# A mixer's two normalisations per tile, moved from VectorE to ScalarE

## The diff under test

The subtraction of the mean and the multiplication by the reciprocal root, so far one VectorE instruction for each of a tile's four sub-tiles, become one ScalarE activation each, with scale and bias per row. GpSimd makes the bias, minus the mean times the root, with two more instructions. In the order of the states, the first normalisation moves from state 13 to 15, the gain on GpSimd from 14 to 15, and the second statistics and their root from state 2 to 3; the second normalisation moves from state 4 on VectorE to state 7 on ScalarE.

```diff
@@ -627,6 +627,7 @@
         mv = [m.sb(f"mmv{i}", [P, SUB, 2]) for i in range(2)]
         ve = [m.sb(f"mve{i}", [P, SUB]) for i in range(2)]
         rs = [m.sb(f"mrs{i}", [P, SUB]) for i in range(2)]
+        nb = [m.sb(f"mnb{i}", [P, SUB]) for i in range(2)]
         ln = [m.sb(f"mln{i}", [P, SUB, P]) for i in range(2)]
         eps = m.sb("meps", [P, SUB])
         mhalf = m.sb("mmhalf", [P, SUB])
@@ -639,15 +640,15 @@
                  "dt_done softplus_done "
                  "du_ready c_stored c_loaded0 c_loaded1 "
                  "bcast_done dA_ready dbx_ready state_ready hc_ready y_step yb_ready xk_ready "
-                 "out_done bn_done moments_ready var_eps_ready rstd_ready applied "
+                 "out_done bn_done moments_ready var_eps_ready rstd_ready shift_ready applied "
                  "gain_chain x_turned x_stored").split()
         s = {n: m.sem("m_" + n) for n in names}
 
         block = ctx.enter_context(nc.Block())
 
 
-        TAIL = {"stats1": 11, "root1": 11, "apply1": 13, "gain": 14, "stats2": 2, "root2": 2,
-                "apply2": 4, "store": 11, "keep": 2, "gate": 1}
+        TAIL = {"stats1": 11, "root1": 11, "apply1": 15, "gain": 15, "stats2": 3, "root2": 3,
+                "apply2": 7, "store": 11, "keep": 2, "gate": 1}
         PREP_ACT = {"silu": 7, "x40": 8, "mid": 9, "lo": 10, "softplus": 10, "z": 13, "zs": 15}
         PREP_POOL = {"du": 11}
 
@@ -755,8 +756,15 @@
                                         ALU.mult).then_inc(s["hc_ready"], 1)
 
             def root(T, i):
-                pool_rstd(pool, nc, mv[i], ve[i], rs[i], eps, mhalf, s["moments_ready"], s["var_eps_ready"],
-                          s["rstd_ready"], s["applied"], 2 * T + i)
+                k = 2 * T + i
+                pool.wait_ge(s["moments_ready"], k + 1)
+                after(pool, "applied", k - 1)
+                nc.gpsimd.tensor_tensor(ve[i][:, :], mv[i][:, :, 1], eps[:, :], ALU.add).then_inc(s["var_eps_ready"], 1)
+                nc.gpsimd.tensor_scalar(nb[i][:, :], mv[i][:, :, 0], -1.0, None, ALU.mult).then_inc(s["var_eps_ready"], 1)
+                pool.wait_ge(s["var_eps_ready"], 2 * k + 2)
+                nc.gpsimd.tensor_tensor(rs[i][:, :], ve[i][:, :], mhalf[:, :], ALU.pow).then_inc(s["rstd_ready"], 1)
+                pool.wait_ge(s["rstd_ready"], k + 1)
+                nc.gpsimd.tensor_tensor(nb[i][:, :], nb[i][:, :], rs[i][:, :], ALU.mult).then_inc(s["shift_ready"], 1)
 
             def gain(T):
                 x = ln[0][:, :, :]
@@ -1055,6 +1063,18 @@
                 nc.scalar.activation(xk[:, :], XT[:, tile_cols(T)], ACT.Identity, bias=fusb[:, 0:1]
                                      ).then_inc(s["xk_ready"], 1)
 
+            def tail_apply(T, i):
+                src = PI[1][:, :].rearrange("p (j c) -> p j c", j=SUB) if i == 0 else R[:, tile_subs(T), :]
+                act.wait_ge(s["shift_ready"], 2 * T + i + 1)
+                if i == 0:
+                    after(act, "gain_chain", 3 * T)
+                else:
+                    after(act, "x_turned", T)
+                for j in range(SUB):
+                    ins = nc.scalar.activation(ln[i][:, j, :], src[:, j, :], ACT.Identity,
+                                               bias=nb[i][:, j:j + 1], scale=rs[i][:, j:j + 1])
+                ins.then_inc(s["applied"], 1)
+
             def tail_store(T):
                 act.wait_ge(s["x_turned"], T + 1)
                 apart(act)
@@ -1073,6 +1093,10 @@
                 u = 2 * T + d
                 for n in range(S):
                     decay(u, d, n)
+                    if has_prev and d == 0 and n == TAIL["apply1"]:
+                        tail_apply(T - 1, 0)
+                    if has_prev and d == 1 and n == TAIL["apply2"]:
+                        tail_apply(T - 1, 1)
                     if has_prev and d == 1 and n == TAIL["store"]:
                         tail_store(T - 1)
                     if d == 1 and n == TAIL["keep"]:
@@ -1096,6 +1120,8 @@
                         silu_z(u + 1, 1 - d)
 
             def epilogue():
+                tail_apply(TILES - 1, 0)
+                tail_apply(TILES - 1, 1)
                 tail_store(TILES - 1)
 
             drive(act, prologue, unit, epilogue)
@@ -1143,14 +1169,6 @@
                     dve.wait_ge(s["gain_chain"], 3 * T + 3)
                     src = R[:, tile_subs(T), :]
                 bn_norm(dve, nc, src, st[i], mv[i], s["bn_done"], s["moments_ready"], s["rstd_ready"], 2 * T + i)
-
-            def tail_apply(T, i):
-                src = PI[1][:, :].rearrange("p (j c) -> p j c", j=SUB) if i == 0 else R[:, tile_subs(T), :]
-                if i == 0 and (not isinstance(T, int) or T >= 1):
-                    dve.wait_ge(s["gain_chain"], 3 * T)
-                if i == 1 and (not isinstance(T, int) or T >= 1):
-                    dve.wait_ge(s["x_turned"], T)
-                bn_apply(dve, nc, ln[i], src, mv[i], rs[i], s["rstd_ready"], s["applied"], 2 * T + i)
 
             def prologue():
                 to_state(0, 0, 0)
@@ -1169,22 +1187,16 @@
                     if has_prev and d == 0:
                         if n == TAIL["stats1"]:
                             tail_stats(T - 1, 0)
-                        if n == TAIL["apply1"]:
-                            tail_apply(T - 1, 0)
                     if has_prev and d == 1:
                         if n == TAIL["stats2"]:
                             tail_stats(T - 1, 1)
-                        if n == TAIL["apply2"]:
-                            tail_apply(T - 1, 1)
 
             def epilogue():
                 T = TILES - 1
                 T_of[0] = T
                 gate(2 * T + 1, 1)
                 tail_stats(T, 0)
-                tail_apply(T, 0)
                 tail_stats(T, 1)
-                tail_apply(T, 1)
 
             drive(dve, prologue, unit, epilogue)
 
```

## The program it belongs to

```python
def _mamba_dir(x, ...):                      # once forward, once on the flipped sequence
    delta = softplus(dt @ dt_w.T + dt_b)
    deltaA = exp(delta[..., None] * A)       # 16 states per channel, 256 channels
    dBx = delta[..., None] * Bc[:, :, None, :] * xi[..., None]
    h = dA_t * h + dBx_t                     # a scan over the 256 steps
    y = einsum('bdn,bn->bd', h, C_t)
    ...
r = x + fused                                # fused: both directions, one projection
mu, var = mean(r), var(r)                    # first normalisation
attn = (r - mu) * rsqrt(var + 1e-05) * ln_g + ln_b
h = h + attn
x_next = (h - mean(h)) / sqrt(var(h) + 1e-5) # second normalisation, input of the next stage
```

## Baseline

| | before |
|---|---|
| median of 3 runs | 3384.96 us |
| the profiled execution: its own time, its span | 3386.54 us, 3384.7 us |
| VectorE (DVE) busy in the whole span | 2469.7 us, 73% |
| TensorE (PE), GpSimd (POOL), ScalarE (ACT) busy | 87%, 57%, 54% |
| 1200 to 1300 us, inside the mixer: VectorE, TensorE, GpSimd, ScalarE busy | 97.87, 88.80, 72.68, 56.73 us |
| scan of one state, VectorE, mean of 256 | 2284 ns |
| product ahead of a scan, VectorE, mean of 256 | 1208 ns |
| one decay instruction, ScalarE, mean of 512 (two per state) | 712 ns |

### One profiled run, no edit

The page is one execution under the profiler, slowest core; times in us unless marked ns, Lnnn a source line. Parts: engine busy times, 40 slices in busy tenths (PEclk is TensorE's granted clock), DMA queues, the critical chain, the costliest instruction groups (busy, mean ns, idle before and its releaser), DMA issues. The chain is left out here.

```text
span 3384.7 us, 39608 instructions
## 1 busy us (share of the span) xinstructions
PE 2937.5 (87%) x11767; PEld 1807.5 (53%) x11767; DVE 2469.7 (73%) x4229; ACT 1828.9 (54%) x3255; POOL 1939.7 (57%) x1529
## 2 busy tenths in 40 slices
PE   7788888289899898998698999699999779999999
PEld 3344443133344343333376777477777556777676
DVE  2888887579999999999567766456556456666665
ACT  1455554166556565665176777455555445555554
POOL 1888886356777777677574555132323235555555
PEclk9899999599999999999898999899999989999999
DMA  1000000022112121221103210343433164444543
GB/s 43 5 5 5 10 5 1 30 75 76 63 75 76 63 76 63 75 76 64 75 1 81 71 32 20 117 150 113 138 122 129 61 158 105 105 113 113 114 109 90
DMA packets 105716, 245.46 MB, mean 73 GB/s; under 512 B 7706, under 2 KB 46235, under 8 KB 92835
## 3 DMA queue, kind: packets, MB, share of 16 engines
q1 hardware_dynamic: 105506, 242.93, 24.5%
HBM read 205.55 MB, written 37.36 MB: 72 GB/s over the span
## 5 line engine op out<-in xcount | busy, mean ns | idle before, releaser
L753 POOL TENSOR_TENSOR hc<-hs,Cs 128x1024 f32<-128x1024 f32 x256 | 603.3, 2361 | 274.6 <-DVE hs L1123 266.6
L1123 DVE TENSOR_TENSOR_SCAN hs<-dA,dbx 128x1024 f32<-128x1024 f32 x256 | 584.6, 2284 | 21.0 <-ACT dA L1047 2.0
L2356 POOL TENSOR_TENSOR x_hl<-x_hf,x_hh 128x512 fp32r<-128x512 f32 x272 | 352.2, 1297 | 315.5 <-ACT x_hh L2488 314.0
L1047 ACT ACTIVATE dA<-dl,negA 128x510 f32<-128x510 f32 x512 | 339.0, 712 | 320.7 <-DVE hs L1123 320.2
L868 PE MATMUL PY<-hc,ident 128*128 128x512 f32 x1024 | 494.0, 605 | 12.4 <-POOL hc L753 10.5
L1117 DVE TENSOR_TENSOR dbx<-du,dbx 128x1024 f32<-128x1024 f32 x256 | 309.1, 1208 | 45.9 <-PE dbx L860 45.2
L2481 ACT ACTIVATE x_s<-xP 128x512 f32<-128x512 f32 x272 | 161.8, 598 | 256.9 <-PE xP L2406 255.9
L1832 POOL TENSOR_TENSOR th2s<-th,ri 128x256 f32<-128x256 f32 x128 | 79.2, 618 | 385.1 <-DVE ri L2133 384.8
L868 PEld LDWEIGHTS PY<-hc,ident 128*128 128x128 f32 x1024 | 195.5, 192 | 182.3 <-issue 131.9
L1340 POOL TENSOR_TENSOR hl<-hb,hh 128x512 fp32r<-128x512 f32 x128 | 183.8, 1453 | 170.1 <-ACT hh L1518 169.2
L2601 DVE TENSOR_TENSOR xP<-xP,x_share 128x512 f32<-128x512 f32 x256 | 177.5, 693 | 129.0 <-PE xP L2412 75.8
(11 more groups left out here) (300 smaller groups left out, 7373.7 us busy)
## 6 DMA issues: line engine op xcount, KB each, us to landing
Cs<-state_outputs SPq DMA_DIRECT2D x64, 1024.0 KB, 4.7
x_share<-expert_shares SPq DMA_DIRECT2D x128, 512.0 KB, 6.5
head_dots<-dots SPq DMA_DIRECT2D x32, 1024.0 KB, 4.5
by_head<-head_dots SPq DMA_DIRECT2D x32, 1024.0 KB, 4.8
wb<-token_weights SPq DMA_DIRECT2D x8, 2048.0 KB, 13.8
x_raw<-in_x_w SPq DMA_DIRECT2D x24, 272.0 KB, 3.1
wb<-in_e_w SPq DMA_DIRECT2D x2, 2048.0 KB, 10.4
w<-in_tok_w SPq DMA_DIRECT2D x16, 192.0 KB, 2.5
```

Source lines behind the costliest of these rows:

```text
L753: nc.gpsimd.tensor_tensor(hc[n % NHC][:, :, :], hs[n % NHS][:, :, :], Cs[k % 2][:, n % CG:n % CG + 1, :].to_broadcast([P, CH, TOK]), ALU.m ...
L1047: ins = nc.scalar.activation(dst[:, :, lo:lo + L - 1], src[:, :, lo:lo + L - 1], ACT.Exp, scale=negA[:, d, c, n:n + 1])
L1123: nc.vector.tensor_tensor_scan(order(d, hs[n % NHS][:, :, :]), order(d, dA[d][n % NDA][:, :, :]), order(d, dbx[n % 2][:, :, :]), 0.0, ALU. ...
L2356: nc.gpsimd.tensor_tensor(hl[k][:, :], hf[g % 3][:, :], hh[k][:, :], ALU.subtract).then_inc(s["hidden_split"], 1)
```

## Timing with the edit

About level: a run takes 0.32% more time than it did.

The changed kernel takes 3399.6 us (median of 22 runs, 3389.79 to 3407.23) beside 3388.22 us before (22 runs, 3381.64 to 3398.59). The ratio is 1.0032 with a 95% interval of 1.0023 to 1.0041, so it is slower by about 11 us; the range of the prediction ended at 3393. The profiled execution took 3403.08 us, with a span of 3401.3 us, 16.6 us longer than the one profiled before. Of these 16.6 us, 11.2 lie between the first scan and the last store of the mixer, as the table shows; the other 5.4 lie outside it, where the two kernels are the same, and are not put down to the change: the 22 times of the kernel before lie up to 17 us apart.

What follows compares the result with a forecast made beforehand. VectorE was taken to bound the mixer; about 3.1 us less work per tile, nearly all waited away, left 1 us saved in all, against about 1 us more in the serial tail: 3385.5 us, between 3374 and 3393.

Steps and rivals of the forecast that it cites:

- What bounds the kernel: Mixer: VectorE, busy about 97% of the time, sets the pace; at most about 22 us could go.
- The loop through ScalarE: Second normalisation ahead of SiLU delays x projection and broadcast; VectorE waits nearly all of 3.1 us, saving 0 to 0.3 per tile.
- The first normalisation runs into no wait: First normalisation alone on ScalarE: it meets no such wait for the broadcast; 1.36 us per tile by its records.
- The instruction's size: ScalarE's normalisation: four instructions of 128 columns, each below 0.47 us, say 0.3 us, ending near 1248.1.
- The table load then starts 2.0 us late, and so does the broadcast: SiLU's table load and VectorE's next broadcast: both 2.0 us late, the broadcast landing about when VectorE used to want it.
- The serial end: Last tile's serial tail: two longer root chains cost about 1 us more.
- The strongest way to slower: ScalarE takes 0.47 us per instruction and following projections hold the next broadcast: 1.4 us per tile, 3396 us; slower 0.14.

## Looking back

### Why the prediction was wrong: the wait was seen, the clock that it cost was not

The kernel became slower by 0.32% (11 us) because the second normalisation, placed ahead of SiLU on ScalarE, left TensorE idle for 4.4 us in each of six tiles, and its granted clock fell: the x projection behind the wait ran at 0.50 to 0.58 instead of 1.00 and took 3.2 to 3.6 us instead of 1.91. Keeping TensorE busy with throw-away matmuls through that wait, and changing nothing else, brought the time back to that of the kernel before (3386.3 beside 3385.84 us, ratio 0.9999, 0.9989 to 1.001).

- **What bounds the kernel: right.** VectorE's stream of scans and products sets the pace in the mixer. With the two normalisations off VectorE and no new wait (the second one moved behind SiLU, the copies and softplus) the stretch from first to last scan fell from 949.2 to 926.7 us, against the at most 22 us that the prediction read for the removed work, and the kernel took 3368.98 us (ratio 0.9943).
- **The loop through ScalarE: right.** The prediction followed the path from the late root over ScalarE, SiLU and the x projection to the broadcast that VectorE needs, and said that VectorE would wait nearly all of the 3.1 us that it saves per tile. With TensorE's clock held up, VectorE's wait was 3.00 us in each of six tiles. The seventh tile inside the stream has no next unit to prepare and no such wait.
- **The first normalisation runs into no wait: right.** With only that one on ScalarE, VectorE's waits for broadcasts inside the stream were 1.0 us in all (1.5 in the kernel before), and the kernel took 3381.89 us (ratio 0.9985, 0.9972 to 0.9998).
- **The instruction's size: too small.** The prediction took 0.3 us for each ScalarE instruction of 128 columns; the records are 458 and 482 ns long, and four of them take 1.51 and 1.65 us where the prediction had 1.2. The Trainium skill, "ScalarE: Activation LUTs", section "What ACT_TABLE_LOAD costs", gives 186 ns plus 0.833 ns per column, about 93 ns more for each operand that is a pointer per row, and about 93 ns of overlap between neighbours. By that page an estimate for 128 columns with scale and bias per row is 479 ns, and 1.64 us for four. This trace agrees to 3 ns and 0.01 us for the second normalisation (482 ns, 1.65 us); the first is shorter, 458 ns and 1.51 us.
- **The step that failed: "The table load then starts 2.0 us late, and so does the broadcast".** The sum took the x projection, which stands between the table load and the broadcast, at its old length, and so put the clock of a TensorE that had just stood idle at nothing. The projection took 1.91 us in the kernel before, at a granted clock of 1.00, and 3.2 to 3.6 us in the six tiles after, at 0.50 in four of them, 0.52 and 0.58 in the other two; the broadcast behind it took 1.03 us instead of 0.60 in the four tiles at 0.50. To see how late each step was, count from the first statistics of the same tile, on VectorE in the kernel before, the changed one, and the changed one with the throw-away matmuls:

```profile
1213.49 0.88 DVE L557 BATCH_NORM_STATS2 mst<-PI 128x6 f32<-128x128 f32 x4
1222.53 0.88 DVE L557 BATCH_NORM_STATS2 mst<-PI 128x6 f32<-128x128 f32 x4
1213.14 0.88 DVE L557 BATCH_NORM_STATS2 mst<-PI 128x6 f32<-128x128 f32 x4
```

The table load stands 32.61 us behind them in the kernel before (1246.10) and 35.04 in both others (1257.57 and 1248.18): 2.4 us late, which the forecast nearly had. The broadcast, at 1250.90 before, is 2.1 us late with the clock held up (1252.64), as forecast, and 3.4 in the changed kernel (1263.34) although this is the tile with the shortest projection. VectorE's wait so became 5.15 us in four tiles, 4.65 and 4.30 in the other two, against 3.00 with the clock held up. Over the mixer the difference is 958.9 less 946.1, 12.8 us. The forecast was 0.5 us above the kernel before and 11.4 were measured, so the clock is more than the whole of the 10.9 us between them (with it held up, the mixer to its last store is 1.7 us shorter than before); the other 3.3 us from 3385.5 to 3399.6 are the kernel before itself, 3384.96 us in the 3 runs that the prediction had and 3388.22 in the 22 beside the change.

- **The serial end: right in kind.** The two longer root chains and ScalarE's longer groups cost 1.5 us from the last scan to the last store (26.7 beside 25.2); about 1 was forecast.

The sum as measured, first to last scan: 21.6 us saved (a state with the first normalisation took 4.59 us in the trace before, one with the second 5.49, any other 3.50, so 3.08 us in each of seven tiles), six waits of 29.6 us together and 1.2 us of shorter waits behind three of them, which makes 9 us lost; 9.7 were measured. With waits of 3.00 us, six of them make 18.0, and 3.6 would be saved; with the throw-away matmuls 3.1 were saved. The Trainium skill, "TensorE: Matmul & The Clock Gate", section "What's actually happening", tells of the two levels, 1.2 GHz when idle and 2.4 when busy; the granted clock in this trace, 0.50 and 1.00, agrees.

The strongest way to slower that the prediction named, 3396 us, had the sign and nearly the size, with 0.47 us for each instruction and a second broadcast held. The instructions were that long, but with the clock held up VectorE still waited only 3.00 us; the second broadcast was waited for in three tiles, for 0.2 to 0.5 us. That 3396 came near is luck: it did not have the clock.

### What to carry to other kernels

Work that moves off a busy engine is paid for at its new place in the order, not by its length: with the second normalisation ahead of SiLU the kernel was 0.32% slower than before, and with the same instructions four states later, behind SiLU, 0.57% faster. Follow each new wait on an engine to what stands behind it on the other engines, and where it leaves TensorE idle, price the matmuls behind it at the lower clock as well: here 1.91 us became 3.2 to 3.6. When a forecast comes out at nothing because a gain and a wait just cancel, the terms that were left out decide the sign.

### What the runs showed of the hardware that was not expected

TensorE is busy for 88.05 us of the 100 between 1200 and 1300 us in the changed kernel. Even so, behind each idle stretch of 4.4 us the granted clock had fallen: the projection behind it ran at 0.50 in four tiles and took 3.63 or 3.64 us, at 0.52 in one (3.55 us) and at 0.58 in one (3.22 us). With throw-away matmuls in that stretch, and gaps of 0.47 and 0.33 us left, the projection ran at 1.00 and took 1.91 us in all six, and these useless matmuls made the kernel faster than without them (ratios to the kernel before 0.9999 and 1.0032).
